# First layer of a two-part block: tables in PSUM banks, a product in halves, statistics and one projection moved

**Profile.** How to read it: one execution, slowest core, us unless ns; L and a number is a source line. 1 busy time by engine, 2 the same in 40 slices (tenths; PEclk the granted TensorE clock), 3 DMA queues, 4 the chain that set the end, 5 groups by cost and what they waited for, 6 DMA issues and landing times.

```text
span 151.2 us, 3169 instructions; the slowest of 8 cores (148.1 to 151.2 us)
## 1 busy us (share of the span) xinstructions
PE 111.6 (74%) x1036; PEld 92.3 (61%) x1036; DVE 124.5 (82%) x646; ACT 75.1 (50%) x166; POOL 72.5 (48%) x113
## 2 busy tenths in 40 slices
PE   5984387595998789897999999953300696959963
PEld 5963366484777778775779974413200695845952
DVE  1849559999999898987839459999999999899770
ACT  3029241528476573919630323581799110799601
POOL 3243858687979796666726319637100631100000
PEclk9999779999999999999999857995555555899999
DMA  4899999500000000000000000000000000000100
GB/s 112 203 278 331 328 287 358 204 0 0 0 2 7 0 0 0 2 0 0 0 4 0 4 0 2 0 0 2 0 0 0 2 7 4 0 0 4 39 0 35
DMA packets 3328, 8.37 MB, mean 55 GB/s; under 512 B 496, under 2 KB 752, under 8 KB 2928
## 3 DMA queue, kind: packets, MB, share of 16 engines
q1 hardware_dynamic: 3024, 7.88, 16.8%
q10 hardware_dynamic: 288, 0.30, 1.1%
HBM read 7.91 MB, written 0.26 MB: 54 GB/s over the span
## 4 chain that ended last, share of the span: by engine, by line
DVE 42%; PE 33%; POOL 8%; issue 8%; ACT 5%; DMA 2%; DVEq 0%; POOLq 0%
DVE bidx L1073 7%; PE out_bank L341 4%; POOL gcos L804 4%; DVE state L975 4%; DVE eprod L1107 4%; DVE best L1066 3%; PE out_bank L342 3%; DVE posu L1088 3%; DVE X L1137 3%; PE pair_bank L300 3%; DVE st L918 3%; PE low_bank L355 3%; ACT decay L585 2%; DMA small<-small_w 2%; POOL rs L760 2%
## 5 line engine op out<-in xcount | busy, mean ns | idle before, releaser
L760 POOL TENSOR_TENSOR rs<-ve,half_pow 128x4 f32<-128x4 f32 (+2 forms) x13 | 16.1, 1238 | 7.9 <-DVE ve L936 5.8
L568 ACT ACTIVATE scaled<-pair_bank,rs 128x256 f32<-128x256 f32 x30 | 12.2, 470 | 13.8 <-PE pair_bank L300 13.8
L341 PE MATMUL out_bank<-scan_sb,gcos 128*128 128x128 f32 x60 | 12.2, 285 | 7.1 <-POOL gcos L804 6.8
L300 PE MATMUL pair_bank<-wc,xT_sb 128*128 128x256 f32 x64 | 16.4, 403 | 0.5 <-ACT wc L597 0.5
L487 PE MATMUL pair_bank<-Yw,X 128*128 128x16 f16 x128 | 6.9, 172 | 11.4 <-DVE X L1137 11.4
L341 PEld LDWEIGHTS out_bank<-scan_sb,gcos 128*128 128x128 f32 x60 | 9.1, 191 | 9.8 <-POOL gcos L804 9.3
L300 PEld LDWEIGHTS pair_bank<-wc,xT_sb 128*128 128x128 f32 x64 | 12.5, 206 | 2.4 <-ACT wc L597 0.9
L487 PEld LDWEIGHTS pair_bank<-Yw,X 128*128 128x128 f16 x128 | 6.8, 100 | 11.8 <-DVE X L1137 11.7
L918 DVE BATCH_NORM_STATS2 st<-x_sb 128x6 f32<-128x128 f32 x60 | 13.0, 278 | 0.3
L794 POOL TENSOR_TENSOR pin<-cos_part,sin_part 128x512 f32<-128x512 f32 x8 | 10.1, 1268 | 6.3 <-DVE sin_part L964 6.1
L804 POOL TENSOR_TENSOR gcos<-state,table 128x512 f32<-128x512 f32 (+1 forms) x8 | 10.1, 1267 | 5.5 <-DVE state L975 5.5
(11 more groups left out here) (223 smaller groups left out, 325.0 us busy)
## 6 DMA issues: line engine op xcount, KB each, us to landing
x_sb<-x SPq DMA_DIRECT2D x8, 256.0 KB, 8.8
xT_sb<-xT SPq DMA_DIRECT2D x8, 256.0 KB, 8.9
key_sb<-key_w SPq DMA_DIRECT2D x1, 1296.0 KB, 14.0
wq_sb<-query_w SPq DMA_DIRECT2D x1, 1024.0 KB, 17.0
expert_sb<-expert_w SPq DMA_DIRECT2D x1, 1024.0 KB, 19.1
scan_sb<-scan_w ACTq DMA_DIRECT2D x1, 256.0 KB, 6.4
out_dram<-bias SPq DMA_DIRECT2D x2, 128.0 KB, 1.7
small<-small_w ACTq DMA_DIRECT2D x1, 32.5 KB, 3.4
```

The source lines that it names most:

```text
L300: m = pe.matmul(spec_p[c], xT_sb[:, g, c * P:(c + 1) * P], wc[:, :], start=True, stop=True)
L341: pe.matmul(o[:, t], gcos[:, g % 2, t], wout, start=True, stop=False)
L568: ins = act.activation(scaled[:, g % 2, c, :], spec_p[c], ACT.Copy, scale=rs[:, g, c:c + 1])
L760: ins = pool.tensor_tensor(rs[:, k, c], ve[:, k, c], half_pow[:, c], ALU.pow)
```

**Timings so far.**

| What | Before |
|---|---|
| median of three runs | 153.02 us (152.96 to 153.61) |
| the profiled execution's own time | 152.94 us |
| span of its slowest core | 151.2 us |
| busy share VectorE, TensorE, ScalarE, GpSimd | 82%, 74%, 50%, 48% |
| granted TensorE clock of this core, mean | 0.876 |
| `cos_part` on VectorE, 128x512, mean of 8 | 1081 ns |
| `cos_part` of the first group | 0.69 us |
| `gsin` on VectorE, 128x512, mean of 8 | 1374 ns |
| last scan of the eight starts at | 66.78 us |
| scan of the second group, in the chain that ended last, at | 26.15 us |
| product of moments after the loop ends at | 77.3 us |

**Task.**

```python
x = x + attn(layernorm(x))        # x: 8 sequences x 512 positions x 128, float32
x = x + ffn(layernorm(x))

def attn(x):                      # L = 512, D = 128, F = 64
    decay = sigmoid(x @ W_decay + b_decay)
    rot = cos(0.1 * freqs) + 1j * sin(0.1 * freqs)
    u = complex(x @ W_spec)       # 2 x 64 columns: real and imaginary parts
    h[t] = decay[t] * rot * h[t - 1] + u[t]
    return concat(h.real, h.imag) @ W_out

def ffn(x):                       # product keys, batch norm over all tokens
    q = batchnorm(x @ w_q)
    # top 8 of 32 keys on each of two axes, top 8 of the 64 sums, per head
    h = softmax(scores) * gelu(x . down_embed[indices])
    return h @ up_embed[indices]
```

**Change tried.** The tables by which the input is turned are written by ScalarE into a PSUM bank (`turn_p`), from which VectorE reads its operands; copies in SBUF, made after the first group's products, feed the transposes and GpSimd. The transposed sine table stays in a PSUM bank (`sine_p`), the transposed cosine table is copied to SBUF as before. `gcos` is made in two halves, and the output projection waits for the halves one by one. The aggregates of statistics move from behind the scan, ahead of `gsin`, to behind the input products. The first group's statistics go ahead of the coarse phases, the second group's projection ahead of the first transposed inputs. VectorE makes `pin` of the first and the last group. The warming products fall from 18 to 12. Around it, a few small orders change, and two buffers of the last part get another layout.

```diff
-            table = a("table", [P, 2, SEQ])
+            table = a("table", [P, SEQ])
...
+        sine_p, own_p = bank[5], bank[3]
+        turn_p = bank[7].rearrange("p (k c f) -> p k c f", k=2, c=TILES)
...
-        WARM = 18
+        WARM = 12
@@ TensorE
-                    pe.wait_ge(gcos_done, g + 1)
+                    pe.wait_ge(gcos_done, 2 * g + 1)
                     pe.wait_ge(gsin_done, g + 1)
...
-                        if g == LAST and c == HALF:
+                        if c == HALF and g < LAST:
+                            pe.wait_ge(gcos_done, 2 * g + 2)
+                        elif c == HALF:
                             pe.wait_ge(gcos_dve, 1)
...
                     decays_transposed(s)
                     if s == 0:
+                        spectrum(1)
+                    inputs_transposed(s)
+                    if s == 0:
                         tables_transposed()
-                    inputs_transposed(s)
-                    if s + 1 < GROUPS:
+                    elif s + 1 < GROUPS:
                         spectrum(s + 1)
@@ ScalarE
-                act.activation(sines[:, :, 0, :], ph[:, 2, :, :], ACT.Sin, scale=TWO_PI)
+                act.activation(turn_p[:, 1], ph[:, 2, :, :], ACT.Sin, scale=TWO_PI)
                 act.activation(sines[:, :, 1, :], ph[:, 2, :, :], ACT.Sin, scale=-TWO_PI)
                 act.wait_ge(distances, 1)
-                act.activation(cosines[:, :, 0, :], ph[:, 3, :, :], ACT.Sin, scale=-TWO_PI, bias=quarter[:, 0:1])
-                act.activation(cosines[:, :, 1, :], ph[:, 3, :, :], ACT.Sin, scale=-TWO_PI, bias=quarter[:, 0:1]).then_inc(tables, 1)
+                act.activation(turn_p[:, 0], ph[:, 3, :, :], ACT.Sin, scale=-TWO_PI, bias=quarter[:, 0:1]).then_inc(tables, 1)
...
                     if s == 0:
-                        act.wait_ge(table_mm, 1)
-                        act.copy(table[:, 0, :], aux_p)
-                        act.copy(table[:, 1, :], own_p).then_inc(table_done, 1)
+                        act.wait_ge(rotated, 1)
+                        act.copy(sines[:, :, 0, :], turn_p[:, 1])
+                        act.copy(cosines[:, :, 0, :], turn_p[:, 0])
+                        act.copy(cosines[:, :, 1, :], turn_p[:, 0]).then_inc(mirrored, 1)
                     if s + 1 < GROUPS:
                         scale_spectrum(s + 1)
+                    if s == 0:
+                        act.wait_ge(table_mm, 1)
+                        act.copy(table[:, :], out_p).then_inc(table_done, 1)
@@ GpSimd
-                    e = slice(0, SEQ if g < LAST else HALF * P)
-                    pool.tensor_tensor(gcos[:, g % 2, e], state[:, g % 2, e], table[:, 0, e], ALU.mult).then_inc(gcos_done, 1)
+                    for h in range(2 if g < LAST else 1):
+                        e = slice(h * HALF * P, (h + 1) * HALF * P)
+                        pool.tensor_tensor(gcos[:, g % 2, e], state[:, g % 2, e], table[:, e], ALU.mult).then_inc(gcos_done, 1)
@@ VectorE
                 rotation_rates()
+                first_variances(0)
                 coarse_phases()
-                first_variances(0)
                 fine_phases()
...
                     dve.tensor_tensor(cos_part[:, g % 2, :, :, :], scaled[:, g % 2, :, 0:2 * F].rearrange("p c (r f) -> p c r f", r=2),
-                                      cosines[:, :, :, :], ALU.mult)
-                    dve.tensor_tensor(sin_part[:, g % 2, :, 0, :], scaled[:, g % 2, :, F:2 * F], sines[:, :, 0, :], ALU.mult).then_inc(rotated, 1)
+                                      turn_p[:, 0].unsqueeze(2).to_broadcast([P, TILES, 2, F]), ALU.mult)
+                    dve.tensor_tensor(sin_part[:, g % 2, :, 0, :], scaled[:, g % 2, :, F:2 * F], turn_p[:, 1], ALU.mult).then_inc(rotated, 1)
+                    if g == 0 or g == LAST:
...
+                        dve.tensor_tensor(pin[:, g % 2, :], cos_part[:, g % 2, :, :, :].rearrange("p c r f -> p (c r f)"),
+                                          sin_part[:, g % 2, :, :, :].rearrange("p c r f -> p (c r f)"), ALU.add).then_inc(pin_done, 1)
                     if g == 0:
                         first_variances(2)
+                    else:
+                        aggregated(g + FIRST - 1)
...
                                            initial=0.0, op0=ALU.mult, op1=ALU.add).then_inc(scanned, 1)
-                    if g >= 1:
-                        ins = joined(st2, g - 1, g + FIRST, TILES, counted2)
-                    if g + FIRST < GROUPS:
-                        ins = joined(st1, g + FIRST, g + FIRST, 0, counted1)
-                    ins.then_inc(stats, 1)
...
-                    dve.tensor_tensor(gsin[:, g % 2, :], state[:, g % 2, :], table[:, 1, :], ALU.mult).then_inc(gsin_done, 1)
+                    dve.tensor_tensor(gsin[:, g % 2, :], state[:, g % 2, :], sine_p, ALU.mult).then_inc(gsin_done, 1)
```

More of the change, by code:

```diff
@@ L208, in build @@
             distance = a("distance", [P, 2, P, RC], F16)
-            low_part, both = (wq_sb[:, k:k + 4 * TB * LO].rearrange("p (b t c) -> p b t c", b=2, c=2 * LO) for k in (0, 4 * TB * LO))
+            low_part, both = (wq_sb[:, k:k + 4 * TB * LO].rearrange("p (b l r t) -> p b l r t", b=2, l=LO, r=2) for k in (0, 4 * TB * LO))
             out_sb = bias[:, 0:SEQ]
@@ L214, in build @@
         spec_p = [bank[c // 2][:, c % 2 * IN_W:(c % 2 + 1) * IN_W] for c in range(TILES)]
-        pin_p, dec_p, out_p, aux_p, gram_p, own_p = bank[2], bank[3], bank[4], bank[5], bank[6], bank[7]
+        pin_p, dec_p, out_p, aux_p, gram_p = bank[2], bank[3], bank[4], bank[5], bank[6]
+        sine_p, own_p = bank[5], bank[3]
+        turn_p = bank[7].rearrange("p (k c f) -> p k c f", k=2, c=TILES)
         wide_p = bank[0:CHUNKS]
@@ L218, in build @@
         sim_p = None, bank[0], bank[1], bank[2]
-        last_p = bank[5]
+        last_p = bank[1]
         hidden_p = [bank[i] for i in (7, 2, 0, 3, 7, 4, 5, 6)]
@@ L233, in build @@
         ident_done, centre_done, centre_mm, wc_done = sem("ident_done"), sem("centre_done"), sem("centre_mm"), sem("wc_done")
-        fine_done, table_mm, table_done = sem("fine_done"), sem("table_mm"), sem("table_done")
+        fine_done, mirrored, table_mm, table_done = sem("fine_done"), sem("mirrored"), sem("table_mm"), sem("table_done")
         first_ready, stats, ready, last_ready, rooted = sem("first_ready"), sem("stats"), sem("ready"), sem("last_ready"), sem("rooted")
         spec_mm, scaled_act, scaled_dve, dec_mm, decay_done = sem("spec_mm"), sem("scaled_act"), sem("scaled_dve"), sem("dec_mm"), sem("decay_done")
-        rotated, pin_done, pin_mm = sem("rotated"), sem("pin_done"), sem("pin_mm")
+        rotated, turned, pin_done, pin_mm = sem("rotated"), sem("turned"), sem("pin_done"), sem("pin_mm")
         scanned, gcos_done, gcos_dve, gsin_done = sem("scanned"), sem("gcos_done"), sem("gcos_dve"), sem("gsin_done")
@@ L309, in decays_transposed @@
                     after(pe, decay_done, g)
+                    if g == 4:
+                        pe.wait_ge(own_done, 1)
                     for c in range(TILES):
@@ L314, in tables_transposed @@
                 def tables_transposed():
-                    pe.wait_ge(tables, 1)
+                    pe.wait_ge(mirrored, 1)
                     for c in range(TILES):
                         t = slice(c * P, (c + 1) * P)
-                        pe.transpose(aux_p[:, t], cosines[:, c, :, :].rearrange("p r f -> p (r f)"), ident[:, :])
-                        m = pe.transpose(own_p[:, t], sines[:, c, :, :].rearrange("p r f -> p (r f)"), ident[:, :])
+                        pe.transpose(out_p[:, t], cosines[:, c, :, :].rearrange("p r f -> p (r f)"), ident[:, :])
+                        m = pe.transpose(sine_p[:, t], sines[:, c, :, :].rearrange("p r f -> p (r f)"), ident[:, :])
                     m.then_inc(table_mm, 1)
@@ L331, in scan_out @@
                 def scan_out(g):
-                    pe.wait_ge(gcos_done, g + 1)
+                    pe.wait_ge(gcos_done, 2 * g + 1)
                     pe.wait_ge(gsin_done, g + 1)
                     after(pe, x1_done, g)
+                    if g == LAST:
+                        pe.wait_ge(scaled_act, GROUPS)
                     for c in range(TILES):
@@ L383, in _ @@
                     if s == 3:
+                        pe.wait_ge(decay_done, 4)
                         for c in range(TILES):
@@ L390, in _ @@
                 pe.wait_ge(own_done, 1)
+                pe.wait_ge(rotated, GROUPS)
                 hidden(0)
@@ L393, in _ @@
                 pe.wait_ge(scanned, GROUPS)
-                pe.wait_ge(scaled_act, GROUPS)
                 for l in range(1, EARLY):
@@ L616, in _ @@
                         act.copy(xn2T[:, :], own_p).then_inc(own_done, 1)
+                    if s >= 3:
+                        normalise2(s - 3)
+                    if s >= 1:
+                        with_eps(s + 2)
                     decays(s)
                     if s == 0:
```

(71 more changed lines are left out.)

**Forecast.** GpSimd was to limit the loop's step at 5.9 to 6.0 us. Six steps gaining 4.5 us and a second scan 3.5 us earlier made 8 us, less a few tenths: 145.3 us, range 143.0 to 148.5.

**Effect.** The edit saved 4.8% of the run time.

| | before | after |
|---|---|---|
| median | 153.13 us (152.96 to 153.61, 4 runs) | 145.77 us (145.01 to 146.67, 4 runs) |
| ratio, 95% interval | | 0.9517 [0.9452, 0.9582] |
| span of the slowest core in the profile | 151.2 us | 144.4 us |
| granted clock of that core, mean | 0.876 | 0.834 |
| spans of all cores | 148.1 to 151.2 us | 140.5 to 144.4 us |

7.4 us less, 4.8%. The profiled execution after took 146.19 us. In some executions of a kernel one half of the chip is slower than the other; the medians of the experiments are over all executions, their ratios over the others alone, whose medians are 154.1 us (two executions) for 153.19, 144.54 for 144.98, 148.5 for 148.58 and 148.67 for 149.0.

What follows compares the result with a forecast made beforehand.

Steps and rivals of the forecast that it cites:

- `gsin` and `cos_part`: VectorE's table products in the first layer's loop: `gsin` near 0.68 us, `cos_part` near 0.7 instead of 1.2.
- Six steps of the loop: First layer's loop: each of six steps gains 0.75 us, 4.5 us together.
- the start: Ahead of the loop: earlier statistics, fewer warming products and an earlier `pin` bring the second scan about 3.5 us forward.
- What limits the step: Loop step: GpSimd's products, the transposes, scan and waits give 5.9 to 6.0 us; TensorE has 5.75 us of work.
- A saving of VectorE's work: Loop step: 1.2 us less on VectorE, leaving about 5.6 us of work.
- the earlier projection: Loop step: the output projection can start about 0.85 us after the scan instead of 2.0.
- The second scan: First layer's loop: expected about 3.5 us earlier, after copied tables made behind the second projection take some gain back.
- The first scaled inputs: Ahead of the loop: earlier statistics and fewer warming products bring them about 1 us forward.
- The rival: Loop and first groups: PSUM operands do not free VectorE, ScalarE's table copies add waits; 154 us, chance of slower 0.03.

**Why the prediction was right, and where it was not.**

**The main cause of the gain is that VectorE reads one operand of its table products from PSUM.** With that put into the kernel before, and only the banks and waits that it needs, the kernel took 147.83 us instead of 153.2. With that alone taken out of the changed kernel's loop, it took 153.19 us instead of 145.8: all the other parts together gave no time without it (their earlier start still showed as 1.2 us at the last scan, and was lost behind it at a lower granted clock). Beside a GpSimd product with SBUF operands, a VectorE product with both operands in SBUF and the GpSimd product run one after the other. In the kernel before, GpSimd started first and `gsin` ended 0.54 us behind the end of `gcos`, whether it had started 0.36 us behind its start (1.44 us long) or 0.11 us (1.71 us long). With the tables of the loop back in SBUF VectorE started 0.05 us ahead: `gsin` took 0.69 us, the two halves of `gcos` 2.36 us instead of 1.42, and VectorE's next product 1.09 us instead of 0.69. With one operand in PSUM both keep their own pace. The Trainium skill, "SBUF — State Buffer", section "🔬 SBUF: two separate sides", calls the port pair that the two engines share "an **exclusive lock**, not a bandwidth split", which a VectorE operation with two SBUF inputs takes against a GpSimd operation that reads SBUF, and whichever starts first keeps it for the whole instruction. By that rule each of these readings follows, and the traces agree. Starts that are nearly equal do not tell which was first: in the first group of the kernel before the profile has `gcos` 0.04 us ahead of `gsin`, and `gcos` paid, 1.82 us for 1.27. The forecast took the 0.66 us of this `gsin` for its time without a rival; that was right by its size, though `gcos` ran beside it.

**The forecast of the time, 145.3 us against 145.77 measured, was right for this reason, and close in part by luck.** `gsin` and `cos_part` were forecast at about 0.7 us and took 0.69. The page of before named `gcos` as what released the projection, 0.64 us before it started; the forecast read it as waiting for `gsin`, and with `gsin` faster that gap went to 0.04 to 0.1 us. Six steps of the loop were to gain 0.75 us each, and gained 4.65 us together, 0.78 each. But the start gained 1.8 us where 3.5 were forecast, the end of the kernel gave 0.5 us that no term had, and the medians lie 0.6 us further apart than the two spans that these gains are read from.

**What limits the step was named wrongly.** GpSimd was to limit it at 5.9 to 6.0 us. In the step of 5.71 us the path through GpSimd (scan, `gcos`, its input product, `pin`, transposes) was done after 5.50 us, and VectorE had no gap: its work was the limit. The next step took 6.19 us, the one that has the extra transposes, and there TensorE's queue ran without a gap into the next projection. In the three after it, of 5.66, 5.79 and 5.86 us, VectorE waited 0.5 to 1.0 us for TensorE's projection or for ScalarE's scaled inputs. The mean of these five steps was 5.84 us, so the size was nearly right by other engines' hands.

**A saving of VectorE's work is not what shortened most steps, but the earlier projection.** In the last three steps of the kernel before VectorE was idle 0.69 us ahead of the residual, and each step was 6.77 us long all the same: scan, `gcos`, the wait of 0.64 us for `gsin`, projection, residual, its statistics, scan. With the banks alone this wait fell by 0.58 us and the step by 0.56, to 6.21 us. With `gcos` in one piece and all the rest of the change the kernel took 148.26 us and the step 6.21 us again, by the same chain; its first half takes 0.54 us less than the whole, and 6.21 less 0.54 is within 0.01 us the shortest step, 5.66 us. In the mean 0.37 us of it shows, before one of the other limits is met.

**The halves of `gcos` count only once the operands are in PSUM**, as far as was tried. With the halves and all the rest, but the tables in SBUF, the steps took 6.89 us on average. And without the halves the rest of the change adds nothing to the banks that the time shows: 148.26 us against 147.83 with the banks alone.

**The place of the aggregates was worth nothing.** Back behind the scan, the kernel took 144.98 us. `gsin`, behind them, then ends later and the projection starts 2.41 us after the start of the scan instead of 2.06. Yet the steps take 5.88 us in the mean, against 5.84, as the other limits are met first.

**The start was mis-sized.** The second scan was to come 3.5 us earlier. It came 1.8 us earlier on the slowest core (26.07 to 24.25), 2.3 us by the medians of the cores (25.7 to 23.4) and 2.4 us between the cores that kept the full clock (24.48 to 22.07). So even at the full clock 1.1 us of the forecast was missing. The first scaled inputs did come 0.9 us and the first scan 2.0 us earlier; the transposed inputs were ready at 15.2, but VectorE still had two groups of statistics ahead of the scan, until 16.6. On the slowest core the first output projection then ran at half the clock: TensorE was granted 0.50 from 20 to 24 us there and 1.00 on another core, the eight pairs of products took 0.63 us each instead of 0.39 and started 0.43 us apart instead of 0.22.

**The early projection of the second group keeps the new start from being worse than the old one.** With only this projection put back behind the transposes the kernel took 149.0 us, and the second scan had a median of 27.2 us, 1.5 us later than in the kernel before. On its slowest core TensorE sat idle 2.36 us, worked on at half the clock, the projection took 3.61 us, and ScalarE, which has to scale it ahead of copying the cosine table, held `gcos` of the first group until 21.76 instead of 17.95. In the kernel before the table was copied at 15.11, ahead of that work. So these 3 us are not what the start gained over the kernel before.

**Not in the sum at all** was the last part's new layout: the closing product takes 0.69 us where it took 1.01 to 1.04, and this with the wait ahead of it makes the end 0.67 us shorter (from the start of ScalarE's first closing copy to that of the last matrix products, 4.15 to 3.48 us). Of this 0.48 us was left between the moments and the end. It was not tried by itself.

**The rival did not occur.** It had PSUM operands that do not free VectorE, and waits of the added table copies that hold the first groups, at 154 us. Operands in PSUM did free VectorE, and the added table copies cost no wait of the loop: the last of them ends at 16.7 us, within the first scan, behind which the table is first read.

**What to carry to other kernels.**

Where VectorE and GpSimd both work on SBUF operands in the same stretch, put one operand of VectorE's two-input operations into PSUM, constant tables first; here this alone took 153.2 us to 147.83. A duration that doubles when the other engine is busy, and doesn't when it is idle, is the sign, and it may be either engine that pays. Then look at what the trace names as releaser: a gap between its end and the start of the waiting engine means that another operand was the last. Cutting a product in halves or reordering a queue pays only on what is the limit after that, so try it last. And look for the limit in several steps of a loop, not in one: in five steps of the changed kernel it lay on VectorE once, on TensorE once and elsewhere in the other three.

**What the runs showed of the hardware.**

- The slow-down is not a fixed tax on VectorE. `gsin` lost 0.75 us when GpSimd's `gcos` started 0.36 us ahead of it (1.44 against 0.69); with VectorE 0.05 us ahead, the two halves of `gcos` lost 0.94 us beside `gsin` and `cos_part` (2.36 against 1.42), and `cos_part` 0.40 us (1.09 against 0.69).
- The granted clock was the largest difference between cores of one run. In the changed kernel TensorE of all eight cores sat idle 2.63 to 2.64 us ahead of the first output projection. Three cores stayed at the full clock behind it and five fell to half, one of them as it resumed and the others within the next 1.2 us. The windows from 16 to 22 us, core 3 (span 144.4 us) and core 5 (span 141.3 us), columns as printed:

```profile
core 3: us, PE busy (x) PEld busy (x) DVE busy (x) ACT busy (x) POOL busy (x), PEclk, DMA share, GB/s
16.00:18.00 2.00, 0.10 (x1) 0.00 (x0) 1.97 (x6) 0.72 (x2) 1.05 (x2) 1.00 1.16 359
18.00:20.00 2.00, 1.27 (x6) 1.27 (x7) 2.00 (x9) 0.22 (x1) 2.00 (x3) 0.52 0.91 297
20.00:22.00 2.00, 2.00 (x11) 2.00 (x11) 0.50 (x3) 0.07 (x1) 1.86 (x3) 0.50 1.05 363
```

```profile
core 5: us, PE busy (x) PEld busy (x) DVE busy (x) ACT busy (x) POOL busy (x), PEclk, DMA share, GB/s
16.00:18.00 2.00, 0.00 (x0) 0.00 (x0) 1.97 (x5) 0.45 (x1) 1.05 (x2) 1.00 1.13 304
18.00:20.00 2.00, 1.54 (x13) 1.54 (x14) 2.00 (x11) 0.30 (x1) 1.86 (x4) 1.00 0.98 308
20.00:22.00 2.00, 1.70 (x15) 1.44 (x14) 1.65 (x7) 0.69 (x1) 2.00 (x2) 1.00 0.99 315
```

On core 3 the second scan came 2.2 us later than on core 5 (24.25 and 22.07). 0.50 is the lower of the two levels, 1.2 GHz against 2.4. The time is that of the slowest of eight cores, so such a fall may well be a part of what spreads the four times of the changed kernel from 145.01 to 146.67 us; that was not shown.
